# Graph layer: the destination logits go to the source features' bank, and ScalarE copies both

### What is the reference?

```python
h = relu(layernorm(x))
he = (h @ W_embed).reshape(n, 4, 32)
z = einsum(he, a_src)[src] + einsum(he, a_dst)[dst]      # logits, 4 per edge
e = exp(leaky(z) - segment_max(leaky(z), dst)[dst])
prob = e / segment_sum(e, dst)[dst]
x = x + segment_sum(he[src] * prob, dst) + h @ W_lin + bias
h = relu(layernorm(x))                                   # second layer
msg = (relu([h[src], h[dst], edge_attr] @ W1 + b1) @ W2 + b2) * sigmoid(edge_attr @ Wa + ba)
out = x + (h + segment_sum(msg, src))
```

### What does the change do?

`H` gets four more values per edge column, behind the source logits, and `ZD` becomes a view of them. The destination rows' product is split: 128 columns go on into the group's `psB` bank, and a product of its own, with the same flipped rows as weights and the four logit columns of `wls` as the moving side, writes columns 132 to 135 of the source features' bank. ScalarE's copy takes 136 columns in place of 132, and VectorE's copy is gone. The bias product covers 384 columns in place of 388 in those banks.

```diff
-        HW = D + HEADS
+        HZ = D + HEADS
+        HW = HZ + HEADS
         H = sb("H", [P, COLS * HW])
         H3 = H[:, :].rearrange("p (j w) -> p j w", w=HW)
-        Z = H3[:, :, D:HW]
+        Z = H3[:, :, D:HZ]
+        ZD = H3[:, :, HZ:HW]
...
-        ZD = sb("ZD", [P, COLS, HEADS])
...
-        run = ZD[:, :, :]
+        run = ZD
...
                 b = psB[g]
-                if edges(it):
-                    nc.vector.tensor_copy(ZD[:, edge(it, g):edge(it, g) + 1, :], b[:, 3 * D:3 * D + HEADS].unsqueeze(1))
                 nc.vector.tensor_tensor(OT[u][:, g, :].rearrange("p (r s d) -> p r s d", r=3, s=2)[:, lo:hi, 1, :],
...
-                lo, hi = 0 if nodes(it) else 2 * D, 3 * D + HEADS if edges(it) else 2 * D
+                lo, hi = 0 if nodes(it) else 2 * D, 3 * D if edges(it) else 2 * D
...
                 if edges(it):
-                    last = nc.tensor.matmul(b[:, 2 * D:3 * D + HEADS], t[:, DST * D:(DST + 1) * D], wls[:, :],
-                                            start=False, stop=True, skip_group_check=True)
+                    nc.tensor.matmul(b[:, 2 * D:3 * D], t[:, DST * D:(DST + 1) * D], wls[:, 0:D],
+                                     start=False, stop=True, skip_group_check=True)
+                    last = nc.tensor.matmul(a[:, HZ:HW], t[:, DST * D:(DST + 1) * D], wls[:, D:HZ], start=True, stop=True,
+                                            skip_group_check=True)
                 last.then_inc(mm_done, 1)
```

More of the change, by code:

```diff
@@ L893, in gnn_program @@
         DG = [BD[:, 8704 + u * 512:9216 + u * 512].rearrange("p (c q) -> p c q", q=P) for u in range(4)]
-        TW, JOIN = BD[:, 10752:10752 + HW], BD[:, 10884:10884 + D]
+        TW, JOIN = BD[:, 10752:10752 + HZ], BD[:, 10884:10884 + D]
         rec = BD[:, 11012:11076].rearrange("p (n c h) -> p n c h", n=4, h=HEADS)
@@ L897, in gnn_program @@
         tot, drop = small[:, 0:2, :], small[:, 2:4, :]
-        w_head, w_tail, denom = small[:, 4, :], TW[:, D:HW], small[:, 5, :]
+        w_head, w_tail, denom = small[:, 4, :], TW[:, D:HZ], small[:, 5, :]
         m_h, m_t = (Nf[:, 512 + n * 256:768 + n * 256] for n in range(2))
@@ L1105, in sums_vector @@
             dve.wait_ge(sc_carry, 1)
-            nc.vector.scalar_tensor_tensor(denom, ps[7][:, D:HW], 1e-30, w_head, ALU.max, ALU.add).then_inc(sc_chain, 1)
+            nc.vector.scalar_tensor_tensor(denom, ps[7][:, D:HZ], 1e-30, w_head, ALU.max, ALU.add).then_inc(sc_chain, 1)
             n[0] += 1
@@ L1151, in sums_tensor @@
             pe.wait_ge(sc_tailw, 1)
-            nc.tensor.matmul(ps[7][:, 0:HW], carry_mask, TW, start=True, stop=True).then_inc(sc_carry, 1)
+            nc.tensor.matmul(ps[7][:, 0:HZ], carry_mask, TW, start=True, stop=True).then_inc(sc_carry, 1)
             pe.wait_ge(sc_h1, ITS + 1)
```

### Where does the old version spend its time?

The page is one execution under the profiler, slowest core; times in us unless marked ns, Lnnn a source line. Parts: engine busy times, 40 slices in busy tenths (PEclk is TensorE's granted clock), DMA queues, the critical chain, the costliest instruction groups (busy, mean ns, idle before and its releaser), DMA issues.

```text
span 1637.9 us, 23870 instructions
## 1 busy us (share of the span) xinstructions
PE 1143.6 (70%) x6191; PEld 863.7 (53%) x6191; DVE 1170.9 (71%) x3896; ACT 779.0 (48%) x2040; POOL 1107.9 (68%) x984
## 2 busy tenths in 40 slices
PE   2667777787777677544545445977678998998875
PEld 1556655565556555444445443654455665666654
DVE  3777877777777777976777785856566767777852
ACT  2577776777777777644554541322222222222221
POOL 6266666666666664166666666777777888888886
PEclk8687887778777888776776765988888899898988
DMA  4366666666666665444545442333333333333333
GB/s 124 106 206 188 200 197 187 207 198 188 199 194 199 199 186 156 149 146 144 158 141 164 151 126 81 51 54 51 55 50 52 53 52 52 53 56 53 54 42 29
DMA packets 182160, 202.71 MB, mean 124 GB/s; under 512 B 25033, under 2 KB 134609, under 8 KB 182025
## 3 DMA queue, kind: packets, MB, share of 16 engines
q1 hardware_dynamic: 124111, 129.55, 24.5%
q0 software_dynamic: 56240, 71.10, 22.3%
q10 hardware_dynamic: 1674, 0.53, 0.1%
HBM read 90.62 MB, written 109.66 MB: 122 GB/s over the span
## 4 chain that ended last, share of the span: by engine, by line
DVE 28%; POOL 20%; PE 20%; issue 15%; another core or an unknown queue 8%; ACT 5%; DMA 2%; SPq 0%; DVEq 0%; POOLq 0%; ACTq 0%
POOL out_dram L1297 14%; POOL XE L1283 6%; PE bank L871 4%; PE bank L868 4%; DVE H L972 4%; PE bank L855 4%; PE bank L874 3%; DVE BD L579 3%; DVE st L541 3%; DVE st L1024 2%; DVE BD L1017 2%; PE bank L865 2%; DVE BD L1021 2%; DVE H L975 2%
## 5 line engine op out<-in xcount | busy, mean ns | idle before, releaser
L1199 POOL DMA_INDIRECT out_dram<-BD,BS x196 | 203.3, 1037 | 148.2 <-DVE BD L1021 90.4
L1283 POOL DMA_INDIRECT XE<-out_dram,gidx x188 | 187.1, 995 | 59.6 <-issue 55.2
L1146 PE MATMUL bank<-BD 128*128 128x128 f32 x392 | 109.2, 372 | 150.2 <-DVE BD L1017 90.0
L855 PE MATMUL bank<-ident,BD 128*128 128x128 f32 x588 | 127.0, 332 | 93.7 <-DVE BD L555 77.0
L794 ACT ACTIVATE BD<-BD,nmr,rstd 128x128 f32<-128x128 f32 x392 | 171.0, 485 | 39.7 <-DVE nmr L562 25.7
L1297 POOL DMA_INDIRECT out_dram<-BS,sx x100 | 159.8, 1598 | 41.7 <-issue 36.3
L1297 POOL DMA_INDIRECT out_dram<-TS,sx x96 | 153.9, 1603 | 33.6 <-issue 29.9
L1146 PEld LDWEIGHTS bank<-BD 128*128 128x128 f32 x392 | 85.6, 269 | 163.6 <-issue 163.6
L871 PE MATMUL bank<-wls,TS 128*128 128x128 f32 x784 | 150.8, 326 | 26.0 <-ACT TS L805 26.0
L183 POOL DMA_INDIRECT XE<-in_x_dram,gidx x104 | 106.9, 1028 | 84.8 <-DVE BD L579 52.2
L868 PE MATMUL bank<-wes,TS 128*128 128x132 f32 x392 | 115.0, 382 | 66.8 <-issue 38.2
(11 more groups left out here) (238 smaller groups left out, 3116.3 us busy)
## 6 DMA issues: line engine op xcount, KB each, us to landing
out_dram<-BD SPq DMA_DIRECT2D x96, 512.0 KB
BD<-out_dram SPq DMA_DIRECT2D x1024, 0.5 KB
base_rows<-BD SPq DMA_DIRECT2D x49, 256.0 KB
BD<-base_rows SPq DMA_DIRECT2D x49, 256.0 KB
H<-BD SPq DMA_DIRECT2D x49, 256.0 KB
XN<-in_x_dram SPq DMA_DIRECT2D x13, 512.0 KB
BD<-bond_rows SPq DMA_DIRECT2D x49, 128.0 KB
bond_rows<-in_edge_attr_dram SPq DMA_DIRECT2D x50, 125.0 KB
```

The lines of the kernel that those rows point to most:

```text
L855: last = nc.tensor.transpose(psT[g % 2][:, q * D:(q + 1) * D], rows[q], ident[:, :])
L1146: nc.tensor.matmul(ps[6][:, 0:D], DG[u][:, c, :], BS4[u][:, c, :], start=first, stop=final, skip_group_check=True)
L1199: pool.indirect_dma_start(out, bass.IndirectOffsetOnAxis(sidx[:, it * G4 + c:it * G4 + c + 1], 0), RO4[u][:, c, :], None, bounds_check=lim ...
L1283: pool.indirect_dma_start(XS4[u][:, c, :], None, halves, bass.IndirectOffsetOnAxis(gidx[:, j, 0:1], 0), bounds_check=None, oob_is_err=Fals ...
```

### How long did it take before?

| | before |
|---|---|
| measured, median of three | 1643.95 us |
| profiled execution, its time / its span | 1639.64 us / 1637.9 us |
| busy: TensorE products, VectorE, ScalarE, GpSimd | 70%, 71%, 48%, 68% |
| mean granted TensorE clock, whole span | 0.816 |
| 200 to 550 us, busy of VectorE in each 100 us | 76 to 79 us |
| 200 to 550 us, busy of TensorE in each 100 us | 75 to 77 us |
| granted clock at 303 to 305 us, at 319 to 321 us | 0.50, 1.00 |

### Faster or slower?

Slower: a run takes 1.3% more time than it did.

The changed kernel takes 1671.02 us (median of 10 runs, 1661.92 to 1675.23) against 1650.44 us for the kernel before in the same comparison (10 runs, 1640.79 to 1653.4). The ratio is 1.0128, 95% interval 1.0102 to 1.0155: slower by about 21 us. (A ratio here is estimated over the runs of a comparison; it can differ from the quotient of the two medians by up to 0.002.) The profiled execution took 1661.32 us, with a span of 1659.6 us.

What follows compares the result with a forecast made beforehand. VectorE and TensorE were taken to set the row stage's end in turns. The added product's +22 us less 14 us for the dropped copy gave +8 us: about 1652 us, range 1636 to 1668.

Steps and rivals of the forecast that it cites:

- TensorE holds about half of the chain, so an added product costs: Row stage, 200 to 550 us: TensorE's products, flips and bias rows hold nearly half of the chain.
- The four-column product costs about half of the old one: Each edge column: weights load again for both passes, unhidden; 0.11 us full clock, 0.22 halved; 196 x 0.16 x 0.7 = 22 us.
- The clock was taken as it stood: Row stage: the added product was priced at 0.16 us per edge column, with no shift between clock levels counted.
- The copy that goes gives back 12 to 15 us: VectorE's 157 ns copy in 196 edge columns: at most 21 us, on the chain in perhaps two thirds, so 12 to 15.
- The sum, +8 us and 1652 us: Whole kernel: +22 us for the added product less 14 us for the copy; range 1636 to 1668 us.
- ScalarE's four more columns and the wider pitch of the logits cost nothing: ScalarE's copy growing by four columns was taken as nothing; the logits' wider pitch should not change the scans.
- The rival that the later release of VectorE by the longer chain of products is what costs: Edge groups: the added product releases VectorE and the next flip later; releasing early returns 12 us or more; no chance given.
- The rival on the other side: Row stage: four-column passes cost 0.03 us each, mostly in waits; copy gives 15 us; 1634 us; faster by over 0.5%: 0.22.

Runs made afterwards that it cites:

- the filler: The changed kernel with one more half-precision product of 256 columns on the three bias rows in each edge group: 1664.93 us, ratio 1.0228.

### Why the prediction had the direction right and the size wrong

**The main cause of the loss** of about 21 us is TensorE's clock. The change splits the destination rows' product, and the added product of four columns left TensorE at its lower level, 1.2 GHz, for far longer in the row stage: a mean granted clock of 0.71 in place of 0.82, which is about 359 us at the lower level in place of 215 us. In the kernel before no stretch at that level within the row stage was longer than 10.2 us; in the changed one 12 were, the longest 47.8 us. With the same product widened from 4 to 128 columns, and so with more work, the clock was 0.85 and the time 1630.2 us against 1631.48 us before (ratio 1.0002, 0.9977 to 1.0028), while the changed kernel was at 1.0128. With the product split alone, its second part in the old bank and VectorE's copy kept, the kernel was at 1.0172 with a clock of 0.70, and with that second part widened at 1.0001 with 0.89.

How a low clock turns into time: at the halved level a group of the changed kernel takes TensorE 3.62 us from one product of source rows to the next, and from 251 to 261 us TensorE was busy for 10.00 of 10.00 us while VectorE was busy for 6.82. At the full level, in a group without a wait around 300 us, the same distance is 1.97 us (298.42 to 300.39 us in the chain), less than the 2.2 us that VectorE needs for a group on average (452.49 us busy over 208 groups). So by these averages TensorE sets the pace when halved and VectorE when not. Not all of that loss shows in the end, since some of it replaces waits that TensorE had before: it was idle for 151 us of the row stage before (597.00 - 445.63) and for 76 us after (619.00 - 542.77).

What the traces show of the level is this. In the kernel before it fell behind waits: TensorE idled 1.85 us ahead of 314.7 us, and at 315 us the clock fell to the half. With TensorE busy again it came back each time, and no halved stretch of the row stage was longer than 10.2 us. In the changed kernel it stayed halved from 251 to 261 us, and from 625 to 655 us, although TensorE showed no idle time in these stretches. The Trainium skill, page "TensorE: Matmul & The Clock Gate", section "What's actually happening", says that the lower clock is the default and that activity releases it. The fall behind idle time agrees with that (1.85 us idle, then 0.51 from 315 to 317 us); the stretch with 10.00 of 10.00 us busy at 0.50 does not, if activity is read as the busy time of the profile. The measurement decides: busy time in these rows does not tell whether the clock will rise. A further run says the same: the changed kernel with one more half-precision product of 256 columns on three weight rows in each edge group had TensorE busy for 557 us of the row stage in place of 543, a clock of 0.72, and a ratio of 1.0228.

Point by point:

- **TensorE holds about half of the chain, so an added product costs.** The share is right: 47.0% of the chain between 200 and 550 us before, 61.4% after. What was drawn from it holds for the product of four columns, since the split alone made the kernel slower by 28 us (21 to 35), but not for added work as such: the product of 128 columns is more work and cost nothing measurable.
- **The four-column product costs about half of the old one, 0.11 us at the full clock and 0.22 at the halved one, 22 us in sum.** The mechanism for its own price, that the same weights are loaded again with no long product to hide them, is in the trace: from the start of its loads to that of the next ones took 0.14 us at the full clock and 0.28 us at the halved one, against 0.22 and 0.43 us for a product of 128 columns. The Trainium skill, page "TensorE: Matmul & The Clock Gate", section "Step-by-step: what each phase is for", has the next weights load while the current product runs. The trace agrees, in that each load starts before the product ahead of it ends. By these distances the price was about a quarter low; the chain's own pieces, 0.12 and 0.23 us, agree with it. By the chain a whole group without a wait takes 3.62 us in place of 3.32 us (303.42 to 306.74 us before) at the halved clock, and 1.97 us in place of 1.80 us (296.03 to 297.83 us before) at the full one, so the whole turn grew by 0.30 and 0.17 us.
- **The clock was taken as it stood.** This is the step that failed, and with it the 22 us. The sum gave the new product one price of 0.16 us, between those of the two levels, in 70% of the columns, and never asked whether it would move the levels. It moved some 144 us of the stage to the lower one (359 - 215), and there every product and flip, not the new one alone, became dearer: the untouched product of the node rows went from 326 to 352 ns a pass. The split's loss of 28 us lies near the 22 us forecast for it by luck: with the clock at 0.85 or 0.89 the same loads with thirty-two times the columns cost nothing that could be measured. That the direction came out right is in part the same luck, since the direction rested on this term.
- **The copy that goes gives back 12 to 15 us.** Wrong in size. With VectorE's copy of 157 ns left out alone the kernel was at 0.9982 (0.9955 to 1.0008), 3 us, 7 at most. The forecast counted the copy on the chain in two thirds of the columns. VectorE sat idle for 134.3 us ahead of these copies in the kernel before, 91.5 us of it until the destination product was done; my reading is that its shorter turn mostly moves such a wait.
- **The sum, +8 us and 1652 us.** The measured difference is +21 us. The forecast's 22 - 14 became 28 - 7 or so by the ratios (1.0172 for the split alone, 1.0128 for the whole change; they come from different comparisons, and their intervals overlap). Of the 19 us between 1652 us and the measured 1671.02 us, 6.5 us are the kernel before itself, which stood at 1650.44 us in that comparison and not at 1643.95 us.
- **ScalarE's four more columns and the wider pitch of the logits cost nothing.** Right: 268 to 272 ns for the copy, and what follows the row stage, with the logits in the wider pitch, took 969.9 us in both kernels.
- **The rival that the later release of VectorE by the longer chain of products is what costs** was part of the forecast's count ("the output is only released after it"). With VectorE released ahead of the four-column product the kernel stayed at 1.0132 (1.0088 to 1.0177), against 1.0128 (1.0102 to 1.0155) without that. It is not the main cause, and what it carries does not stand out of the noise.
- **The rival on the other side, passes of 0.03 us each and the copy's full 15 us.** Neither came: the product's two passes took 0.12 to 0.28 us, and the copy was worth 3 us, 7 at most.

Left open: how much of the 21 us is the own time of the four-column passes and how much the lower clock, in exact shares. The widened kernels bound the first at about nothing when the clock is 0.85 to 0.89 (their intervals reach to 4 or 5 us), and no kernel ran with the four-column product at the old clock of 0.82. The clock was moved only by the width of that product, so that it and not something else about the short passes costs the time is read from the trace: the instructions that nobody touched became slower with it. Why the wide product keeps the clock up where the four-column one and the filler do not was not found; the filler differs from the wide one in its weight rows and its number type at once.

### What carries over to other kernels?

Before a product is split or a small one added to a stage in which TensorE swings between its two clock levels, read the granted clock of the stage beside its busy time, and price the added work with the chance that the level moves: here the fall from 0.82 to 0.71 came with four columns a group, and with 128 the clock was 0.85. Widening such a product with columns that nobody reads is worth a trial. When a stage got slower, compare the mean time of an instruction that the change did not touch; if it grew, look at the clock before looking at waits. A copy of an engine that waits for TensorE in the same stage is worth little: here 30.8 us of busy time were worth 3 us, 7 at most.

### What did the runs show of the hardware that was not expected?

- A product with thirty-two times the columns on the same weights made the kernel faster: 1.0002 against 1.0128 (and 1.0001 against 1.0172 for the split alone), with the row stage's granted clock at 0.85 against 0.71 (0.89 against 0.70).
- TensorE can be shown busy without a gap for ten microseconds and more and remain at 1.2 GHz (10.00 of 10.00 us at 0.50 from 251 to 261 us, and three times over from 625 to 655 us). In the row stage halved stretches of over 10.2 us appear only in the four kernels with the four-column product; the kernel before, the one without VectorE's copy and both widened ones have none.
- A half-precision product of 256 columns on three weight rows in each group added TensorE work and left the clock at 0.72 (0.71 without it).
- From the start of their loads to that of the next, two full-precision passes of four columns take 0.28 us at the halved clock where two of 128 columns take 0.43 us, and 0.14 us against 0.22 us at the full one.
